# The first stage of an attention and mixture kernel rebuilt: q split by GpSimd, selects in three sets, first keys sent head by head

**Profile.** The page is one execution under the profiler, slowest core; times in us unless marked ns, Lnnn a source line. Parts: engine busy times, 40 slices in busy tenths (PEclk is TensorE's granted clock), DMA queues, the critical chain, the costliest instruction groups (busy, mean ns, idle before and its releaser), DMA issues.

```text
span 257.5 us, 3800 instructions; the slowest of 8 cores (252.7 to 257.5 us)
## 1 busy us (share of the span) xinstructions
PE 245.1 (95%) x1312; PEld 89.4 (35%) x1312; DVE 192.4 (75%) x413; ACT 167.0 (65%) x338; POOL 50.5 (20%) x66
## 2 busy tenths in 40 slices
PE   5699999999999999999999999999999999999982
PEld 1244533233433333232333323233333523234551
DVE  3647849998887898879999997889897243546772
ACT  2397745777776786666778766667877776732530
POOL 6082029907700100400020030002000400000300
PEclk9997979999999999999999999999999999999998
DMA  5325521302482252100000010000001000000102
GB/s 139 89 42 96 152 53 40 116 30 78 111 203 71 74 150 62 44 4 0 0 2 5 0 44 3 0 0 4 3 3 43 4 0 0 0 3 0 61 1 71
DMA packets 8093, 11.60 MB, mean 45 GB/s; under 512 B 3636, under 2 KB 5236, under 8 KB 7708
## 3 DMA queue, kind: packets, MB, share of 16 engines
q1 hardware_dynamic: 7600, 11.17, 16.8%
q10 hardware_dynamic: 468, 0.12, 0.3%
HBM read 7.75 MB, written 2.70 MB: 41 GB/s over the span
## 4 chain that ended last, share of the span: by engine, by line
PE 84%; DVE 10%; DMA 2%; issue 1%; ACT 1%; ACTq 0%; DVEq 0%
PE ps L893 22%; PE ps L869 20%; PE ps L854 20%; PE ps L667 4%; PE ps L803 3%; DVE hm L1447 3%; PE ps L774 2%; DMA place<-in_ident 2%; PE ps L743 2%; PE ps L644 1%; PE ps L767 1%; PE ps L729 1%; PE ps L694 1%; PE ps L718 1%; DVE X L1290 1%
## 5 line engine op out<-in xcount | busy, mean ns | idle before, releaser
L1149 ACT ACTIVATE probs<-ps 128x512 f32<-128x512 f32 x256 | 131.5, 609 | 43.5 <-PE ps L854 43.5
L1447 DVE TENSOR_REDUCE hm<-ps 128x1 f32<-128x512 f32 x224 | 137.6, 681 | 21.2 <-PE ps L869 20.8
L854 PE MATMUL ps<-Qs,Ks 111*128 111x512 bf16 x256 | 91.8, 380 | 0.0
L869 PE MATMUL ps<-Ks,Qs 108*128 108x512 bf16 x224 | 84.7, 385 | 0.9 <-DVE X L1290 0.6
L893 PE MATMUL ps<-probs,V 128*32 128x512 f32 x512 | 62.0, 599 | 0.0
L869 PEld LDWEIGHTS ps<-Ks,Qs 108*128 108x128 bf16 x224 | 22.1, 98 | 55.3 <-DVE hm L1447 33.9
L854 PEld LDWEIGHTS ps<-Qs,Ks 111*128 111x128 bf16 x256 | 24.8, 98 | 32.0 <-ACT probs L1149 12.5
L1565 POOL TENSOR_TENSOR mparts<-mts,ones 16x128 bf16<-16x128 f32 x16 | 6.2, 389 | 138.8 <-ACT mts L1055 138.1
L893 PEld LDWEIGHTS ps<-probs,V 128*32 128x32 f32 x512 | 13.1, 109 | 29.5 <-issue 15.2
L1281 DVE CUSTOM_DVE_ANT_0 probs<-ps,probs 128x512 f32<-128x512 f32 x16 | 10.3, 689 | 4.9 <-PE ps L674 2.6
L674 PE MATMUL ps<-Qs 32*128 32x512 f32 x32 | 12.8, 728 | 0.0
(11 more groups left out here) (130 smaller groups left out, 177.0 us busy)
## 6 DMA issues: line engine op xcount, KB each, us to landing
Qs<-q_scratch SPq DMA_DIRECT2D x18, 144.0 KB
Ks<-k_scratch SPq DMA_DIRECT2D x6, 288.0 KB
Ks<-k_first_scratch SPq DMA_DIRECT2D x4, 288.0 KB
q_scratch<-parts_all SPq DMA_DIRECT2D x3, 288.0 KB, 9.4
X<-in_x SPq DMA_DIRECT2D x4, 192.0 KB, 4.6
den<-r_scratch SPq DMA_DIRECT2D x3, 256.0 KB
Ks<-parts_all SPq DMA_DIRECT2D x8, 72.0 KB
k_scratch<-parts_all SPq DMA_DIRECT2D x3, 192.0 KB, 2.5
```

Source lines behind the costliest of these rows:

```text
L854: mm = pe.matmul(ps[:, bank, n * queries:(n + 1) * queries], Ks[0:ROWS, b, g, j, kt * P:(kt + 1) * P], Qs[0:ROWS, b, half, g, j, tile * P: ...
L869: pe.matmul(ps[:, bank_of("search", m), :], Qs[0:PAIRS, b, half, g, h, qt * P:(qt + 1) * P], Ks[0:PAIRS, b, g, h, kh * HALF:(kh + 1) * HAL ...
L1149: nc.scalar.activation(probs[:, a % PROB_BUFS, j, :], ps[:, SCORE_BANKS[HG * a + j], :], ACT.Exp, scale=SCALE).then_inc(exp_done, 1)
L1447: nc.vector.tensor_reduce(hm[u % 2][:, h, qt, kh:kh + 1], ps[:, bank_of("search", n), :], AX.X, ALU.max).then_inc(max_done, 1)
```

**Timings so far.**

- time, median of 3 runs: 259.87 us (259.68 to 259.94)
- the profiled execution: 259.3 us; the slowest core's span 257.5 us (core 3)
- spans of cores 0 to 7: 256.9, 254.2, 255.7, 257.5, 252.7, 256.3, 253.4, 257.0 us
- mean granted TensorE clock of cores 0 to 7: 0.981, 0.992, 0.988, 0.982, 0.996, 0.982, 1.000, 0.983
- busy on core 3: TensorE 95%, VectorE 75%, ScalarE 65%, GpSimd 20%
- chain that ended last: TensorE 84%, VectorE 10%
- one projection of V in the first stage (8 f32 matmuls): 1.13 us
- ScalarE's copy, then cast of q (L1111, L1113): 0.59 us, 0.62 us
- two of the second image's four projections (L729, 4 matmuls): 1.88 us
- ScalarE's second-image normalisation (L1136): 1.24 us
- SyncE's 7 issues of the high key parts (L424): 5.91 us, from 14.52

**Reference program.**

```python
def attention(x):                     # x: 16 x 96 x 32 x 32, N = 1024 places, 8 heads of 12
    qkv = einsum('bnc,oc->bno', tokens(x), w_qkv)
    attn = softmax(einsum('bhnd,bhmd->bhnm', q, k) * 12 ** -0.5)
    return einsum('bhnm,bhmd->bhnd', attn, v) @ w_proj + b_proj

def mixture(x):                       # 4 experts, the best 2 of each place, over all places
    coef = ...                        # from the gate's two largest
    return sum(coef[e] * (relu(x @ w1[e] + b1[e]) @ w2[e] + b2[e]))

x = x + attention(group_norm(x))      # 32 groups of 3 channels
x = x + mixture(group_norm(x))
```

**Change tried.**

- VectorE, in place of ScalarE, copies q out of PSUM, and makes q0 before the second image's mean; GpSimd makes all three parts of q. ScalarE's cast of q's high and middle part goes.
- Both projections of V move into the shared search loop (after its tiles 5 and 11).
- The 8 selects are issued in three sets, part by part across the heads of a set. Set one (3 tiles) stands before the search, set two (4) after slot 8, set three (1) after slot 9. All copies of them are ScalarE's (two were VectorE's). The 6 filler matmuls (`keep_warm(6, MXB)`) go.
- GpSimd normalises the second image, after its split of the first maxima. The second image's four projections all stand in slot 10.
- The keys of the group that is searched first (group 1) are broadcast from SBUF by 12 DMAs, three for each head, and the search waits for one head at a time; group 0 still takes the way by DRAM. The last five of these DMAs stand behind the DMAs of the first maxima. Attention waits for all four heads.
- Two small loads at the start change places.

```diff
-SECOND = {UNIT: (0,), UNIT + 1: (1, 2), UNIT + 2: (3,)}
 SELECT_BANKS = (SC + 1, SC + 2, SC, ACC)
-SELECT_ORDER = ((1, 0), (1, 1), (1, 2), (0, 0), (0, 1), (1, 3), (0, 2), (0, 3))
-SELECT_AHEAD = 5
-BY_DVE = ((1, 2), (1, 3))
-BY_ACT = tuple(tile for tile in SELECT_ORDER if tile not in BY_DVE)
+SELECT_SETS = (((1, 0), (0, 1), (0, 2)), ((0, 0), (1, 1), (1, 2), (0, 3)), ((1, 3),))
+SELECT_ORDER = tuple(tile for tiles in SELECT_SETS for tile in tiles)
 FIRST_MAX = UNIT - 0.5
+V_AT = (5, 11)
+V_OUT_AT = (7, 13)
...
+            def send_k(g, j, k, done):
 
                 r = VW * j + D * g
-                sp.dma_start(Ks[0:PARTS * D, 0, g, j], parts_all[r:r + D, 1, 0].unsqueeze(1).broadcast_to(
-                    [D, PARTS, N])).then_inc(k_in[0][g], 16)
-
-            def store_k_first(g):
-
-                for done in (k_mid, k_parts):
-                    sp.wait_ge(done, HALVES)
+                sp.dma_start(Ks[k * PARTS * D:(k + 1) * PARTS * D, 0, g, j], parts_all[r:r + D, 1, k].unsqueeze(
+                    1).broadcast_to([D, PARTS, N])).then_inc(done, 16)
+
+            def store_k_first():
+
                 for j in range(HG):
-                    r = VW * j + D * g
-                    sp.dma_start(k_first_dram[g, :, :, j].rearrange("p d n -> d p n"), parts_all[r:r + D, 1, 1:PARTS]).then_inc(
-                        k_first_out[g], 16)
-
-            def load_k_first(g):
-
-                sp.wait_ge(k_first_out[g], 16 * HG)
+                    r = VW * j
+                    sp.dma_start(k_first_dram[:, :, j].rearrange("p d n -> d p n"), parts_all[r:r + D, 1, 1:PARTS]).then_inc(
+                        k_first_out, 16)
+
+            def load_k_first():
+
+                sp.wait_ge(k_first_out, 16 * HG)
                 for k in range(1, PARTS):
-                    sp.dma_start(Ks[k * PARTS * D:(k + 1) * PARTS * D, 0, g].rearrange("p h n -> p (h n)"),
-                                 k_first_dram[g, k - 1].rearrange("d h n -> d (h n)").unsqueeze(1).broadcast_to(
-                                     [D, PARTS, HG * N])).then_inc(k_in[0][g], 16)
+                    sp.dma_start(Ks[k * PARTS * D:(k + 1) * PARTS * D, 0, 0].rearrange("p h n -> p (h n)"),
+                                 k_first_dram[k - 1].rearrange("d h n -> d (h n)").unsqueeze(1).broadcast_to(
+                                     [D, PARTS, HG * N])).then_inc(k_group, 16)
...
                 sp.wait_ge(k_hi, HALVES)
+                send_k(1, 0, 0, k_head[0])
+                send_k(1, 1, 0, k_head[1])
+                sp.wait_ge(k_mid, HALVES)
+                send_k(1, 0, 1, k_head[0])
+                send_k(1, 2, 0, k_head[2])
+                sp.wait_ge(k_parts, HALVES)
+                send_k(1, 0, 2, k_head[0])
+                store_k_first()
+                for k in range(1, PARTS):
+                    send_k(1, 1, k, k_head[1])
+                load_k_first()
                 for j in range(HG):
-                    send_k_high(1, j)
-                for j in range(HG - 1):
-                    send_k_high(0, j)
-                for g in (1, 0):
-                    store_k_first(g)
-                load_k_first(1)
-                load_k_first(0)
-                send_k_high(0, HG - 1)
+                    send_k(0, j, 0, k_group)
                 place_max(0)
+                send_k(1, 3, 0, k_head[3])
+                for j in range(2, HG):
+                    for k in range(1, PARTS):
+                        send_k(1, j, k, k_head[j])
...
+                def select_q(tiles):
+
+                    if tiles is SELECT_SETS[0]:
                         pe.wait_ge(select_set, PARTS)
-                        for done in (q_hi, q_mid, q_parts):
-                            pe.wait_ge(done, 1)
-                    if g == 1 and j < HG - 1:
-                        pe.wait_ge(raised_by, SHARED - HG + 2 + j)
-                    elif g == 1:
-                        pe.wait_ge(max_done, SHARED)
-                    elif (1, j) in BY_ACT:
-                        pe.wait_ge(put_act, BY_ACT.index((1, j)) + 1)
-                    else:
-                        pe.wait_ge(put_dve, BY_DVE.index((1, j)) + 1)
-                    rows = slice(VW * j, VW * j + UNITS * D)
+                        pe.wait_ge(q_parts, PARTS)
+                    for g, j in tiles:
+                        if placed_before(g, j):
+                            pe.wait_ge(q_put, placed_before(g, j))
+                        elif j < HG - 1:
+                            pe.wait_ge(raised_by, SHARED - HG + 2 + j)
+                        else:
+                            pe.wait_ge(max_done, SHARED)
                     for k in range(PARTS):
-                        mm = pe.matmul(ps[0:PAIRS, SELECT_BANKS[j], :], select[rows, g, k],
-                                       parts_all[rows, 0, k, 0:HALF], start=k == 0, stop=k == PARTS - 1)
-                    mm.then_inc(select_mm, 1)
-
-                def q_placed(g):
-
-                    for by, done in ((BY_ACT, put_act), (BY_DVE, put_dve)):
-                        last = [i for i, tile in enumerate(by) if tile[0] == g]
-                        if last:
-                            pe.wait_ge(done, last[-1] + 1)
+                        for g, j in tiles:
+                            rows = slice(VW * j, VW * j + UNITS * D)
+                            mm = pe.matmul(ps[0:PAIRS, SELECT_BANKS[j], :], select[rows, g, k],
+                                           parts_all[rows, 0, k, 0:HALF], start=k == 0, stop=k == PARTS - 1)
+                            if k == PARTS - 1:
+                                mm.then_inc(select_mm, 1)
+
+                def q_placed(g, heads):
+
+                    pe.wait_ge(q_put, max(SELECT_ORDER.index((g, j)) for j in heads) + 1)
...
                     m = searched(t) + i
-                    if t % UNIT == 0 and i == 0:
-                        pe.wait_ge(k_in[b][g], k_loaded(b))
-                        q_arrived(b, half, g)
+                    if qt == 0 and kh == 0:
+                        k_arrived(b, g, (h,))
+                        q_arrived(b, half, g, (h,))
...
                 project_pad(1, 0, 0)
                 project_pad(1, 1, 1)
+                project_pad(0, 0, 2)
                 do_jobs(FIRST_MEANS + 2)
-                project_pad(0, 0, 2)
                 pe.wait_ge(w_in, W_ALL)
-                do_jobs(UNIT - 2)
                 for n in range(SHARED + 2):
                     if n < SHARED:
                         difference(n)
                     if n >= 2:
                         score_half(n - 2)
-                for n in range(HG - 1):
-                    select_q(n)
-                do_jobs(UNIT - 1)
-                for n in range(HG - 1, SELECT_AHEAD + 1):
-                    select_q(n)
+                    if n in V_AT:
+                        do_jobs(UNIT - 2 + V_AT.index(n))
+                select_q(SELECT_SETS[0])
                 do_jobs(FIRST_MAX)
-                for n in range(SELECT_AHEAD + 1, len(SELECT_ORDER)):
-                    select_q(n)
-                keep_warm(6, MXB)
                 for slot in range(UNIT, SLOTS):
                     a = attended(slot)
                     if a == 0:
@@ -937,10 +952,16 @@
                                 prob_v(step, j)
                         if j == (2 if slot < ALL else HG - 1):
                             do_jobs(slot)
+                        if slot == UNIT + 2 and j == 1:
+                            project_second(0)
                     if slot == UNIT:
+                        select_q(SELECT_SETS[1])
+                    if slot == UNIT + 1:
+                        select_q(SELECT_SETS[2])
                         project_later()
-                    for i in SECOND.get(slot, ()):
-                        project_second(i)
+                    if slot == UNIT + 2:
+                        for i in range(1, len(PIECES)):
+                            project_second(i)
...
-                act.wait_ge(q0_ready, 1)
-                nc.scalar.copy(q_all, ps[:, PAD_BANKS[2], :]).then_inc(q_all_ready, 1)
-                act.wait_ge(q_all_ready, 1)
-                nc.scalar.copy(parts_all[:, 0, 0, 0:HALF], q_all).then_inc(q_hi, 1)
-                do_jobs(UNIT - 2)
+
+                def k_middle(half):
+
+                    cols = slice(half * HALF, (half + 1) * HALF)
+                    act.wait_ge(k_sub, half + 1)
+                    nc.scalar.copy(parts_all[:, 1, 1, cols], k_rest[:, cols]).then_inc(k_mid, 1)
+
+                k_middle(0)
                 for n in range(SHARED):
                     raise_(n)
-                    if n in (0, 1):
-                        half = n
-                        cols = slice(half * HALF, (half + 1) * HALF)
-                        act.wait_ge(k_sub, half + 1)
-                        nc.scalar.copy(parts_all[:, 1, 1, cols], k_rest[:, cols]).then_inc(k_mid, 1)
-                    if n == 2:
```

(114 more changed lines are left out.)

11 lines of the change are left out of this document (removed).

**After the run.** New time over old: 1.0116, so slower.

| | before | after |
|---|---|---|
| time, median of 10 runs each | 259.74 us | 262.56 us |
| ratio after / before | | 1.0116, 95% interval 1.0085 to 1.0146 |
| spans of cores 0 to 7, profiled execution | 252.7 to 257.5 us | 257.5, 258.4, 260.5, 259.5, 261.6, 260.6, 263.7, 259.7 us |
| mean granted clock of cores 0 to 7 | 0.981 to 1.000 | 0.992, 0.984, 0.963, 0.970, 0.963, 0.984, 0.953, 0.978 |

The change made the kernel slower by 1.2%. The ratios leave out executions in a second, slower state of the chip, and the profiled execution of after (265.46 us, the longest of its ten) is one of these. So its core 0, whose clock stayed at 1.00 through the first stage, is read for the structure, and core 6 for what half a clock adds.

A forecast was written before the change was run, and what follows sets the result against it. The first attention tile was taken to set the end. V (1.1 us), selects (about 2) and filler (2.6) leave the search's front, most given back before slot 11: about 2.2 us less on the slowest core, 257.7 us, range 255.0 to 260.6.

The forecast's parts named there:

- a projection of V, 1.1 us, leaves the front of the search: Ahead of the first search reduction on TensorE: one projection of V, 1.1 us, is taken from in front of the search.
- ScalarE's first raise: Start of the shared loop: ScalarE's first raise, at 16.26 us, comes about 1 us earlier as q's copy and cast leave ScalarE.
- The filler, 2.6 us, leaves the front of the search: Between the first maxima and the search on TensorE: the filler matmuls, 2.6 us, go from in front of the search.
- Search near 30 us: VectorE's first search reduction, at 36.02 us on core 3 before, should start near 30 us.
- 8.5 us of work and 1.3 us of wait in slots 8 to 10: Between search and first attention tile: selects and projections give about 8.5 us of TensorE work and some 1.3 us of wait.
- The first attention tile, forecast at 39.5 to 40.5 us: End of slots 8 to 10: first attention tile near 39.5 to 40.5 us on a core like core 3, from 43.01 us.
- Slow cores may escape half a clock: Before the first attention tile: slow cores gain more if they escape the clock 0.50 stretch, which cost core 3 about 2 us.
- The way to the other side, clock and late keys: Maxima to attention: unfilled idling, half clock in slots 8 to 10 and late last-head keys put slot 11 at 44 us, 261 us total.
- The rival: Follow-up theory on slots 8 to 10: crowding and no filler make the loss; 262 us or more with V and mean back.

**Why the prediction was wrong.**

The prediction was 257.7 us, about 2 us faster; the kernel came out 2.8 us slower. **The main cause is that both projections of V went from their old places into the shared loop**, the f32 search of the first unit that TensorE, ScalarE and VectorE work through together. With V and, as V needs it, the second image's mean put back, the changed kernel took 259.82 us, ratio 1.0000 (0.9977 to 1.0023); with only V moved into the loop, the kernel before took 263.63 us, ratio 1.0142. This explains the loss, not the whole miss: with V and the mean back the kernel is still 2.1 us above the 257.7 us that were forecast. The steps below from the first raise on hold the rest.

- *The step that failed: a projection of V, 1.1 us, leaves the front of the search, at no cost where it goes.* The sum had no term for its new place, and the loop had no room for it. TensorE, ScalarE and VectorE hand tiles to each other through three and four PSUM banks, and 1.13 us of V left VectorE idle for 1.29 and 1.42 us each. At full clock the loop took 13.7 us with V in it and 10.8 us without, in the otherwise changed kernel. The gap between the maxima and the search got 1.0 us shorter for that (1.9 to 0.9 us), so 1.9 us net were lost. In the kernel before, with V moved alone, the loop grew from 11.80 to 14.25 us and the gap shrank only from 4.66 to 4.22 us. The Trainium skill ("TensorE: Matmul & The Clock Gate", Step-by-step: what each phase is for) says that TensorE's queue pulls weight loads ahead of matmuls and leaves the matmuls in program order. The trace agrees: V started at 19.21 us, and the next `difference`, the loop's first matmul of a tile, only at 20.27.
- *What the prediction did not see: what V had been doing in its old place.* It filled the time in which VectorE makes q0, the operand that the loop starts from. Without it TensorE waited 0.74 to 1.20 us ahead of the loop (no wait with it), and the clock then went to half in the loop on 4 of 8 cores, where the loop took 17.0 to 17.3 us; with V and the mean back, on none. The kernel before with V in the loop had a wait of 1.04 to 1.21 us and lost the clock on 5 of 8; the changed kernel with V back but still behind the late mean waited 1.57 to 3.01 us and lost it on 7 of 8. On every core that had a wait for q0 and lost its clock in the loop, the clock fell before the loop's first V started, so V inside the loop did not bring the fall about. That the wait did is what this series of runs suggests; no run filled the wait with something other than V.
- *ScalarE's first raise (its first instruction in the loop) comes 1 us earlier: it did not.* Counted from the start of VectorE's normalisation of the first image, it was 6.41 us later on core 3 before and 6.40 us later on core 0 after. Counted from TensorE's first `difference` it came 1.13 us later on all eight cores, for 1.45 us before: 0.3 us won, and the old kernel with only V moved shows the same 1.13 us. VectorE's first tile came 2.1 us behind that `difference` in both kernels, so even this did not reach it. Inside the loop something was won, 10.8 us for 11.8 us, once V was out of it. Taking q's casts off ScalarE is the likely reason; it was not run alone.
- *The filler, 2.6 us, leaves the front of the search: taken from a core whose clock was at half there.* At full clock the six matmuls took 1.47 us before, and putting them back lengthened the gap from 0.89 to 2.12 us, by 1.2 us. On the five of eight cores that ran them at half clock the term was about right.
- *Search near 30 us:* 31.0 to 33.1 us on the four cores that kept their clock in the loop, 33.6 to 35.1 us on the other four. The gap behind the maxima did shrink, from 4.66 to 0.89 us at full clock.
- *8.5 us of work and 1.3 us of wait in slots 8 to 10:* nearly right at full clock. It took 10.31 us (6.63 us before), 1.75 us of it waits for ScalarE's copies. So at full clock selects and projections gave back what leaving the front had won (3.7 us for 3.8 us), and nothing was left for the forecast gain. The first attention tile, forecast at 39.5 to 40.5 us, ran at 41.9 us on the core that kept its clock and at 44.6 to 49.9 us on the others.
- *Slow cores may escape half a clock: the wrong way round.* After the loop 7 of 8 cores fell to it (5 before), and slots 8 to 10 then took 12.0 to 14.8 us. Over the executions that the ratios rest on the mean granted clock was 0.976 after the change, 0.987 before it, and 0.982 with V and the mean back.
- *The way to the other side, clock and late keys:* half right. The clock fell, in the loop too; the keys were in time. On core 0 the last key DMA was issued by 38.4 us and the DMA queues were quiet from 40.5, ahead of the attention tile at 41.92.

The rival was that slots 8 to 10 and the missing filler make the loss. Moving the selects and projections alone into the old kernel cost 1.56% (264.04 us), so they are not harmless; six of eight cores then waited 0.5 to 2.7 us for keys. But in the changed kernel nothing is left of that loss once V and the mean are back. The change's other parts must pay for it; the profiles point to the shorter loop (10.8 us for 11.8 us) and the keys in time, which no run took apart. With the selects and projections put back, the changed kernel took 266.50 us: TensorE then waited 1.82 and 2.25 us between the sets of selects (core 7), so what they cost in the changed kernel is not measured. The filler put back moved the time by nothing that the interval resolves (264.25 us).

Inside the changed kernel V was not separated from the mean's new place. V back alone took 264.93 us, since V then waited for that mean, and the mean back with V left in the loop was not run. That V carries the loss rests on the old kernel, where the mean stood still and V alone cost 1.42%; how much the mean's new place adds in the changed kernel stays open.

**What to carry to other kernels.**

Before moving work "into" a loop that three engines share, read the loop's own limit: if the busiest engine runs back to back, and the banks between the engines hold only three or four tiles, a block can cost more than its length (here 1.13 us of V left VectorE idle for 1.29 and 1.42 us). Before moving work "away" from a place, look at what its engine waits for there: work that stands in a wait can be free. With V in it no core waited ahead of the loop, and with V gone TensorE waited 0.74 to 1.21 us. And when parts of a change lean on each other (V behind the mean, early search on early keys), undo them in the pairs that the semaphores make, or the run measures a new wait.

**What the runs showed of the hardware.**

- TensorE's granted clock fell to 0.50 behind quite short waits. With 0.74 to 1.86 us of waiting just ahead of the loop it fell in the loop on 17 of 32 cores (one execution each of: after; after with the filler; after with slots as before; before with V in the loop). On each of them it fell between 14.7 and 18.0 us, ahead of the loop's first V. With no wait there it fell on none of 8 cores in one kernel and on 3 of 8 in two others, for a shorter time (the loop grew to 13.0 to 13.3 us there, to 16.0 us and more where it fell behind a wait). Which cores fell differed from execution to execution.
- GpSimd normalised 96x1024 f32 (one multiply, one add, scalars per partition) in 1.18 us, as fast as ScalarE (1.24 us before), while its multiply of 96x1024 by a second operand, written as bf16, took 1.89 us.
